# Attention over 200-step histories on one core: scoring, weighting and summing by halves of a batch of 128 items in one TensorE loop

### What does this kernel compute?

```python
Q = target_item @ W_q                              # (2048, 64) @ (64, 128)
K = jnp.einsum('bld,da->bla', history_sequence, W_k)   # (2048, 200, 64)
V = jnp.einsum('bld,da->bla', history_sequence, W_v)
scores = jnp.einsum('ba,bla->bl', Q, K) / SCALE    # SCALE = 128 ** 0.5
scores = scores * mask[:, 0, :].astype(scores.dtype)
attention = jax.nn.relu(scores)
out = jnp.einsum('bl,bla->ba', attention, V)
out = out @ W_o + target_item                      # (2048, 64)
```

### Which lines change?

All windows, the last too, go through one TensorE loop in halves of a window (two steps each). The history gets eight buffers (two windows), `turned` four slots (one window). A pair of loads is issued once the half that had the buffers two windows earlier is summed. A score matmul has 200 columns instead of 400, and each half has its own bank of scores. VectorE masks a half right after its two steps, with two instructions that don't wait for each other; ScalarE applies the ReLU as it places the weights of a half; GpSimd makes the mask of the eight left-over positions. TensorE sums the first half of a window within that window and the second half between the first scores of the next. The loop begins with a second half that is all zeros, for which VectorE clears two slots of `turned`, and all of `g` is made before the first score. The outputs are added into `tgt_t` and stored from there.

```diff
-        hist = sb("hist", [P, STEPS, TILES, PAIRS, L])
-        turned = sb("turned", [P, 2 * STEPS, TILES * PAIRS, JS, SQ])
+        hist = sb("hist", [P, 2 * STEPS, TILES, PAIRS, L])
+        turned = sb("turned", [P, STEPS, TILES * PAIRS, JS, SQ])
...
         @block.sync
...
+            for s in range(1, 2 * STEPS):
+                load(s, s // STEPS, s % STEPS)
...
-                    free = value((w - 1) * STEPS + s + 1)
-                    sp.wait_ge(scored, free)
-                    sp.wait_ge(rest_done, free)
-                    load(chunk, s)
+                    if s % 2 == 0:
+                        used = value((w - 2) * 2 + s // 2 + 2)
+                        sp.wait_ge(ctx_done, used)
+                    load(chunk, p, s)
...
         @block.gpsimd
...
+            def spread_rest(w):
+                pool.wait_ge(msk_placed, w + 1)
+                ge(pool, att_ready, 2 * w + 1)
+                rest = msk_f[:, MAIN:L].rearrange("p (o l) -> p o l", o=1).broadcast_to([P, PAIRS, REST])
+                own = const[:, C_OWN:C_OWN + SQ].rearrange("p (o l) -> p o l", l=REST)
+                nc.gpsimd.tensor_tensor(msk_rest[:].rearrange("p (o l) -> p o l", l=REST), rest, own, ALU.mult).then_inc(msk_rest_made, 1)
...
         @block.scalar
...
-                for i in range(2):
-                    last = nc.scalar.activation(msk_own[:, i, :], src, ACT.Copy, scale=const[:, C_SEL + i:C_SEL + i + 1])
-                last.then_inc(msk_placed, 1)
+                nc.scalar.copy(msk_f[:], src).then_inc(msk_placed, 1)
+            def place_weights(w, u):
+                act.wait_ge(at_done, 2 * w + u + 2)
                 for g in range(GROUPS):
                     rows = slice(g * SQ, (g + 1) * SQ)
+                    last = nc.scalar.activation(w_all[rows, u, :, :, g].rearrange("p j t r -> p (j t) r"),
+                                                ps_at[rows, 0:(JS + 1) * SQ].rearrange("p (n r) -> p n r", r=8), ACT.Relu)
                 last.then_inc(w_placed, 1)
...
             def window(w, p, pair):
+                place_weights(w - 1, 1)
+                place_mask(w, pair)
+                if not isinstance(w, int) or 0 < w < WINDOWS - 1:
                     place_g(w + 1, 1 - p)
                 read_sums(w - 1, 1)
+                place_weights(w, 0)
+                read_csum(w - 1)
+                read_sums(w, 0)
...
         @block.vector
...
+            def turn(k, p, s):
+                w = k * 2 + p
+                dve.wait_ge(loaded[p][s], (k + 1) * 16)
+                ge(dve, ctx_done, 2 * w + s // 2)
+                nc.vector.transpose(turned[:, s].rearrange("p n j c -> p n (j c)"),
+                                    hist[:, p * STEPS + s].rearrange("p t r l -> p (t r) l")[:, :, 0:MAIN]).then_inc(turned_done, 1)
...
+            def attend(w, u):
+                dve.wait_ge(scored, w * STEPS + 2 * u + 2)
+                dve.wait_ge(msk_rest_made, w + 1)
+                dve.wait_ge(at_done, 2 * w + u + 1)
+                rest = ps_score[u][:, MAIN:L].rearrange("p (o l) -> p o l", o=1).broadcast_to([P, PAIRS, REST])
+                nc.vector.tensor_tensor(att[:, L:L + SQ].rearrange("p (o l) -> p o l", l=REST), rest,
+                                        msk_rest[:].rearrange("p (o l) -> p o l", l=REST), ALU.mult)
+                nc.vector.tensor_tensor(att[:, 0:L], ps_score[u][:, 0:L], msk_f[:], ALU.mult).then_inc(att_ready, 1)
...
+            def window(k, p):
                 for s in range(STEPS):
...
+                        turn(k, p, s)
+                    turn_rest(p, s)
+                    if s == 0 and (not isinstance(k, int) or k >= 1):
+                        add_target(k * 2 + p - 2)
+                    if s % 2 == 1:
+                        attend(k * 2 + p, s // 2)
...
+            for s in (2, 3):
+                nc.vector.memset(turned[:, s], 0.0).then_inc(turned_done, 1)
+                nc.vector.memset(turned_rest[:, s], 0.0).then_inc(rest_done, 1)
...
         @block.tensor
...
-                for q in range(2):
+                for r in range(PAIRS):
                     for t in range(TILES):
-                        op = nc.tensor.matmul(ps[t * COLS:(t + 1) * COLS, 0:2 * L], g_cols[:, p, t, s, q, :],
-                                              hist[:, s, t, 2 * q:2 * q + 2].rearrange("p i l -> p (i l)"),
-                                              start=(s == first and q == 0), stop=(s == end and q == 1),
-                                              tile_position=(0, t * COLS))
+                        op = nc.tensor.matmul(ps_score[u][t * COLS:(t + 1) * COLS, 0:L], g_cols[:, p, t, s * PAIRS + r, :],
+                                              hist[:, p * STEPS + s, t, r], start=(i == 0 and r == 0),
+                                              stop=(i == 1 and r == PAIRS - 1), tile_position=(0, t * COLS))
                 op.then_inc(scored, 1)
...
-            def window(w, p):
-                score(w, p, 0)
-                turn_weights(w - 1)
-                turn_picked(w - 2)
-                score(w, p, 1)
-                sum_first(w - 1, 1 - p, 0)
-                sum_second(w - 1, 1 - p, 0)
-                product(w - 2)
-                score(w, p, 2)
-                sum_first(w - 1, 1 - p, 1)
-                sum_second(w - 1, 1 - p, 1)
-                score(w, p, 3)
+            def window(k, p):
+                w = k * 2 + p
+                turn_weights(w - 1, 1)
+                score(k, p, 0)
+                sum_first(w - 1, 1)
+                score(k, p, 1)
+                sum_second(w - 1, 1)
+                turn_weights(w, 0)
+                score(k, p, 2)
+                sum_first(w, 0)
+                turn_picked(w - 1)
+                score(k, p, 3)
+                sum_second(w, 0)
+                product(w - 1)
...
             find_g(0, ps_at, 0, FIRST)
             find_g(1, ps_turn, 0, FIRST)
-            for s in range(3):
-                score(0, 0, s)
...
                 find_g(u, ps, FIRST + k * REMAIN, FIRST + (k + 1) * REMAIN)
-            score(0, 0, 3)
             pe.wait_ge(const_loaded, 16)
+            pe.wait_ge(first_loaded, 16)
+            pe.wait_ge(zeroed, 3)
             pe.wait_ge(g_kept, 6)
+            with pe.Fori(0, WINDOWS // 2) as k:
+                window(k, 0)
+                window(k, 1)
             last = WINDOWS - 1
+            turn_weights(last, 1)
+            turn_sums(last, 0)
+            sum_first(last, 1)
+            sum_second(last, 1)
+            turn_sums(last, 1)
+            pe.wait_ge(out_ready, last)
+            product(last)
```

More of the change, by code:

```diff
@@ L25 @@
 SU = CU + 2 * SQ
+STEP = TILES * PAIRS * L
 HALF = P // 2
@@ L74, in attention_kernel @@
         ident = const[:, C_ID:C_ID + P]
-        loaded, first_loaded = [sem(f"hist_loaded{s}") for s in range(STEPS)], sem("first_loaded")
+        loaded = [[sem(f"hist_loaded{p}{s}") for s in range(STEPS)] for p in range(2)]
+        first_loaded = sem("first_loaded")
         weights_loaded, const_loaded = sem("weights_loaded"), sem("const_loaded")
@@ L104, in value, with load @@
                 return x if isinstance(x, int) else sp.snap(x)
-            def load(chunk, s):
-                sp.dma_start(hist[:, s].rearrange("p t r l -> p (t r l)"),
-                             history[bass.ds(chunk, 1)].rearrange("o p n -> (o p) n")).then_inc(loaded[s], 16)
+            def load(chunk, p, s):
+                sp.dma_start(hist[:, p * STEPS + s].rearrange("p t r l -> p (t r l)"),
+                             history[bass.ds(chunk, 1)].rearrange("o p n -> (o p) n")).then_inc(loaded[p][s], 16)
             def load_masks(k):
@@ L116, in _ @@
             sp.dma_start(tgt_t[:, 0:FIRST], target_t[:, 0:FIRST]).then_inc(tgt_first_loaded, 16)
-            half = TILES // 2 * PAIRS * L
-            for h, arrived in ((0, first_loaded), (1, loaded[0])):
+            n = STEP // 2
+            for h, arrived in ((0, first_loaded), (1, loaded[0][0])):
                 sp.dma_start(hist[:, 0, 2 * h:2 * h + 2].rearrange("p t r l -> p (t r l)"),
-                             history[0, :, h * half:(h + 1) * half]).then_inc(arrived, 16)
-            load(1, 1)
@@ L123, in _, with window @@
[L123 to L127, removed]
+                             history[0, :, h * n:(h + 1) * n]).then_inc(arrived, 16)
+            for s in range(1, 2 * STEPS):
+                load(s, s // STEPS, s % STEPS)
+                if s == 1:
+                    load_masks(0)
+            def window(w, p, masks=None):
+                if masks is not None:
+                    pair, placed = value(masks), value(w - 1)
+                    sp.wait_ge(msk_placed, placed)
+                    load_masks(pair)
@@ L142, in _ @@
[L142 to L146, removed]
+                    if s % 2 == 0:
+                        used = value((w - 2) * 2 + s // 2 + 2)
+                        sp.wait_ge(ctx_done, used)
```

(106 more changed lines are left out.)

163 lines of the change are left out of this document (40 added, 123 removed).

### What does the profiler show before the change?

One profiled execution on the slowest core, in us unless ns is written; L12 is line 12 of the kernel. 1 busy time (PEld: TensorE's weight loads), 2 busy tenths in 40 slices (PEclk: granted clock), 3 DMA queues, 4 the chain that ended last, 5 costly groups with the idle time before them and its releaser, 6 DMA issues.

```text
span 272.3 us, 9111 instructions
## 1 busy us (share of the span) xinstructions
PE 222.4 (82%) x3912; PEld 116.7 (43%) x3912; DVE 246.7 (91%) x198; ACT 76.0 (28%) x191; POOL 52.7 (19%) x83
## 2 busy tenths in 40 slices
PE   2578788989788795988789697888969697888996
PEld 1113434535344452544345353434435353434664
DVE  0689799999999999999999999999999999999950
ACT  4003602314051512305051411405140330504231
POOL 5000022040402204040310404040120404022040
PEclk9999997999999999999999999999999999999998
DMA  7999999999999999999999999999999999999402
GB/s 261 437 425 423 427 424 424 427 418 425 426 427 427 427 423 423 431 425 427 429 423 421 425 432 427 429 423 421 425 431 431 421 427 423 427 429 425 180 2 77
DMA packets 11387, 107.92 MB, mean 396 GB/s; under 512 B 1392, under 2 KB 2800, under 8 KB 3312
## 3 DMA queue, kind: packets, MB, share of 16 engines
q1 hardware_dynamic: 11088, 107.22, 93.5%
q10 hardware_dynamic: 288, 0.55, 0.6%
HBM read 107.24 MB, written 0.52 MB: 396 GB/s over the span
## 4 chain that ended last, share of the span: by engine, by line
issue 65%; POOL 17%; DMA 10%; PE 4%; DVE 1%; SPq 1%; POOLq 1%; ACT 0%
DMA hist<-history 10%; POOL sums L165 7%; POOL sums L169 5%; POOL sums L171 3%; PE ps_c L393 2%; POOL sums L173 2%; DVE turned L293 1%; PE ps_score L383 1%; POOL picked L177 0%; PE ps_out L462 0%; PE ps_turn L450 0%; POOLq L181 0%; SPq L120 0%; SPq L112 0%; POOLq L166 0%
## 5 line engine op out<-in xcount | busy, mean ns | idle before, releaser
L293 DVE STREAM_TRANSPOSE turned<-hist 128x3072 f32<-128x3072 f32 x62 | 208.3, 3360 | 7.7 <-DMA hist<-history 4.8
L383 PE MATMUL ps_score<-hist,g_cols 128*32 128x400 f32 x1024 | 104.0, 526 | 42.0 <-DMA hist<-history 42.0
L393 PE MATMUL ps_c<-turned,w_all 128*32 128x256 f32 x1536 | 89.0, 379 | 0.5 <-ACT w_all L211 0.5
L393 PEld LDWEIGHTS ps_c<-turned,w_all 128*32 128x32 f32 x1536 | 50.4, 110 | 39.8 <-issue 11.6
L383 PEld LDWEIGHTS ps_score<-hist,g_cols 128*32 128x32 f32 x1024 | 28.1, 112 | 89.4 <-DMA hist<-history 55.8
L165 POOL TENSOR_TENSOR sums<-sums,const 128x640 f32<-128x640 f32 x15 | 18.9, 1258 | 205.9 <-ACT sums L227 205.9
L211 ACT COPY w_all<-ps_at 32x448 f32<-32x448 f32 x60 | 31.4, 523 | 70.5 <-PE ps_at L420 70.0
L227 ACT COPY sums<-ps_c 128x320 f32<-128x320 f32 x32 | 13.6, 426 | 97.4 <-PE ps_c L408 97.4
L302 DVE STREAM_TRANSPOSE turned_rest<-hist 128x128 f32<-128x128 f32 x64 | 17.2, 269 | 0.0
L420 PEld LDWEIGHTS ps_at<-const,att 128*32 128x32 f32 x720 | 12.5, 114 | 7.6 <-DVE att_rest L326 5.1
L204 ACT ACTIVATE msk_own<-msk,const 128x200 f32 (+1 forms) x32 | 13.1, 455 | 7.0 <-DMA msk<-mask 6.6
(11 more groups left out here) (49 smaller groups left out, 70.0 us busy)
## 6 DMA issues: line engine op xcount, KB each, us to landing
hist<-history SPq DMA_DIRECT2D x63, 1600.0 KB, 11.4
hist<-history SPq DMA_DIRECT2D x2, 800.0 KB, 6.1
msk<-mask SPq DMA_DIRECT2D x8, 200.0 KB, 10.6
out<-outs SPq DMA_DIRECT2D x1, 480.0 KB, 2.5
tgt_t<-target_t ACTq DMA_DIRECT2D x1, 448.0 KB, 3.9
w_s<-weights SPq DMA_DIRECT2D x1, 128.0 KB, 2.6
const<-consts ACTq DMA_DIRECT2D x1, 86.0 KB, 2.8
tgt_t<-target_t SPq DMA_DIRECT2D x1, 64.0 KB, 3.7
```

The costliest lines, as they stand in the source:

```text
L293: nc.vector.transpose(turned[:, p * STEPS + s].rearrange("p n j c -> p n (j c)"), hist[:, s].rearrange("p t r l -> p (t r) l")[:, :, 0:MAI ...
L383: op = nc.tensor.matmul(ps[t * COLS:(t + 1) * COLS, 0:2 * L], g_cols[:, p, t, s, q, :], hist[:, s, t, 2 * q:2 * q + 2].rearrange("p i l -> ...
L393: nc.tensor.matmul(ps_c[u][t * COLS:(t + 1) * COLS, 0:CU], w_all[:, j, t, u].rearrange("p g r -> p (g r)"), turned[:, slots, t * PAIRS:(t ...
```

### How fast was the old version?

| | |
|---|---|
| median of 3 runs | 275.09 us (274.39 to 275.23) |
| the profiled execution's own time | 274.12 us |
| its span | 272.3 us |
| busy: VectorE (DVE) | 246.7 us, 91% |
| busy: TensorE matmul (PE) | 222.4 us, 82% |
| busy: ScalarE (ACT) | 76.0 us, 28% |
| busy: GpSimd (POOL) | 52.7 us, 19% |
| DMA | 107.92 MB, mean 396 GB/s |
| granted TensorE clock, mean | 0.991 |

### What happened to the run time?

About level: a run takes 0.47% less time than it did.

The changed kernel takes 273.41 us (median of 5 runs, 273.26 to 274.09) against 274.99 us before (274.39 to 275.23): the ratio is 0.9953, with a 95% interval of 0.9936 to 0.9971, a gain of 0.8 to 1.8 us. The two profiled executions differ less than the medians: the one before took 274.12 us and the one after 274.09 us, and both spans are 272.3 us. The profiled execution of the changed kernel is the slowest of its five runs, and that of the kernel before is faster than any of its five timed runs. A difference of places between the two traces therefore isn't to be read as a gain to a tenth of a microsecond; what follows takes gains from timed runs.

A forecast was written before the change was run, and what follows sets the result against it. DMA was taken as the bound, 15.6 us a window, with the loop level at 15.3 to 15.6; a gain of 3.2 us with VectorE caught up, 1.5 with about half the lag left, gave 273.6 us, range 270.8 to 278.0.

The forecast's parts named there:

- The bound of the steady part: Steady loop: DMA bounds it, four loads and some mask taking 15.6 us a window at 427 GB/s; VectorE just below at 15.45.
- The shorter masking: VectorE in each window: two pairs of independent instructions, about 0.55 us a pair, bring its window from 15.45 to about 15.1 us.
- half its lag left: End of the kernel: VectorE still trails the loads by about half its lag, for a gain of 1.5 us; caught up, 3.2 us.
- The lag that was read from the trace: End of the kernel before: the last turn began at 257.50 us, 2.7 us behind the last landing.
- The figure of 12.2 us from the last turn to the last output: End after the change: turn, masking, weights of 1.38 us, sums of 2.80 us and product need about 12.2 us, against 12.7 before.
- The floor of the landing: Last history load: the change moves no byte less, so its landing near 254.8 us is a floor.
- The third load's turn 2 us late at the start: Start of the loop: the clearing half holds the third turn some 2 us.
- The strongest way to the other side: Loop: the chain of turn, sum and masking takes 15.9 us a window, sixteen windows ending near 279 us; chance of slower 0.30.

### Why the prediction came true, and for which reason

The main cause of the measured gain of 1.6 us (274.99 to 273.41 us) is the order of TensorE's work at the end: after the change only one half of a window is left to be summed behind the last masking, where two were left. With that half summed a second time behind the last masking, and nothing else altered, the changed kernel took 274.98 us, and the kernel before on the same chip 274.98 us too (ratio 0.9999, 0.9987 to 1.0011). That this is the whole measured gain is in part chance: the end shrank by 1.97 us in the traces, by 1.56 through the half and by 0.41 through a product and a turning of sums that now come earlier, and a later start of the end, an estimated 0.4 us in a usual run (1.97 less 1.6), takes the rest back.

- **The bound of the steady part: right.** It was put at the loads, 15.6 us a window. In both traces DMA moves 418 to 435 GB/s in every full slice of 6.81 us behind the first two, and the changed kernel's windows take 15.35 and 15.87 us in turn, 15.6 on average.
- **The shorter masking: larger than forecast, and worth nothing.** It was to bring VectorE's window from 15.45 to about 15.1 us; it brought it to 14.79, as a pair of instructions takes 0.35 us and not 0.55. That VectorE would thereby catch up with the loads and so earn the gain, 1.5 us with half its lag left and 3.2 with none, is the step that failed. (By its own terms, a lag of 2.7 us and 0.5 us at the end, half the lag left makes 1.85 us, not 1.5.) With VectorE's window lengthened to 15.34 us again the changed kernel took 273.52 us, no more than without; with the masking of the kernel before cut from 1.47 to 0.60 us a window that kernel took 274.76 us, ratio 0.9998 (0.9985 to 1.0011). Below the 15.6 us of the loads, VectorE's time comes out of its waits: in the changed kernel it waits 11.3 us in total for loads before a turn, in the lengthened one 4.0.
- **The lag that was read from the trace was not one that a faster VectorE takes away.** The last turn of the kernel before (its first half, at 257.50 us) began 1.5 us or more after the last landing, and the prediction took that for VectorE being behind the loads. In that trace the last masking did wait for this turn: it began at 259.18, 0.78 us after TensorE's last scores had ended (256.85 and 1.55 us). But the lag isn't carried along from window to window: with the shorter masking in the windows ahead the same turn began at 258.05 us, again over 1 us behind the last landing (between 256 and 257 us there). What the change took away stood behind the masking, which ended at 260.34: one of two halves of sums of 2.80 us each. The figure of 12.2 us from the last turn to the last output was near (11.80 measured, 258.35 to 270.15, against 12.7 before), but the comparison began at the wrong event. Counted from the last masking the end shrinks from 9.85 to 7.88 us.
- **The floor of the landing: wrong.** The last load was to land near 254.8 us in both. In the traces it lands near 256 us before and near 258 us after, and the last masking ends 1.93 us later in this pair of traces. The timed runs gain 1.6 us with an end that is 1.97 us shorter, so a usual run loses less ahead of the end than this pair. Why the changed kernel lands later isn't found. With three loads under way instead of up to eight it took 273.22 us, which can't be told from 273.41. The clearing of two slots by VectorE at the start isn't it either: without it the rate from 4 to 8 us stayed at 328 and 358 GB/s and the time was 274.63 us.
- **The third load's turn 2 us late at the start: near in size, wrong in cause.** It began at 20.00 us instead of 17.21, but its releaser was the load, not the sums of the cleared half; with the clearing taken away it still began at 18.99.
- **The strongest way to the other side: its price was right, its cause didn't occur.** A coupled chain of turn, sum and masking was to make a loop of 15.9 us a window, which ends near 279 us. The chain kept the loads' 15.6 us. With VectorE's own work lengthened to 16.01 us a window the changed kernel took 278.95 us; its 14.79 us leave 0.8 us a window to the loads' pace.

So the direction and the number (273.6 forecast, 273.41 measured) were right, and the mechanism that was to give them earned nothing; another part of the same change, which the prediction had counted as 0.5 us, gave the gain. That the number came out so close was luck.

### What carries over to other kernels?

In a loop that is paced by its loads, count what lies behind the last load or the last dependent step, not the share of busy time: here 3 us of sums taken off the end were worth 1.6 us, since a wait for another engine had been hidden behind them, and 0.87 us a window saved on the engine that was 91% busy was worth nothing. An engine that looks late at the end need not be behind the loads: ask whether less work on it would let it start sooner there, or would only make it wait for loads ahead of it, and which instruction the chain goes through next. And when time is added to test an engine's slack, read from the trace how much was really added; a padding that took 0.40 us by itself took 1.05 us beside another engine.

### What did the runs show of the hardware?

A VectorE product of 256 columns took 0.40 us, and 1.05 us where it ran beside a GpSimd sum of 1.26 us that had begun 0.49 us earlier; both its operands were in SBUF. With one operand in PSUM a product of the same size took 0.40 to 0.42 us in all 32 places, also where such a GpSimd sum had begun 0.41 us earlier. The Trainium skill, page "SBUF — State Buffer", section "SBUF: two separate sides", says that a VectorE operation with two SBUF inputs and a GpSimd operation that reads SBUF take the same ports, and that the one that comes second waits for all of the other; this trace agrees, as the product of 1.05 us ended 0.28 us after the sum. A like pair stands in the kernel before: its maximum of two SBUF operands took 0.63 us at 151.65 us, where a GpSimd sum of 0.46 us had begun at 151.60, and 0.37 us at 259.75 with none beside it. The masking of the changed kernel reads its scores from PSUM in both instructions, and its 200-column one keeps 0.35 us on average.

In one execution in which the sum of 3 us had been moved away from ahead of the last masking, TensorE's granted clock was 0.57 and 0.58 on average from 263 to 267 us, most of the time the lower of its two levels (1.2 and 2.4 GHz), behind stretches in which it was busy for 0.27 and 0.86 of 2 us; the next sum took 4.48 us instead of 2.80. An experiment that takes work away from TensorE can so charge its price elsewhere.

The scores of a step, 32 matmul records of 200 columns, take 1.56 us, where 16 of 400 took 1.55: halving the columns cost TensorE nothing here.
